# Cross-attention: two score groups issued side by side, and the third value product moved behind the next pair's values

**Trace summary.** One profiled execution on the slowest core, in us unless ns is written; L12 is line 12 of the kernel. 1 busy time (PEld: TensorE's weight loads), 2 busy tenths in 40 slices (PEclk: granted clock), 3 DMA queues, 4 the chain that ended last, 5 costly groups with the idle time before them and its releaser, 6 DMA issues. The chain is left out here.

```text
span 1646.9 us, 40014 instructions
## 1 busy us (share of the span) xinstructions
PE 1541.1 (94%) x12564; PEld 1402.8 (85%) x12565; DVE 1139.6 (69%) x2708; ACT 939.4 (57%) x2280; POOL 823.0 (50%) x760
## 2 busy tenths in 40 slices
PE   4789999999999999799999999999899889999995
PEld 3689999999999999689998989988888768888884
DVE  4877777877777777577777777778877674333453
ACT  3567777777777777344444444444356666654442
POOL 2578888887888887322222222222155663722221
PEclk8799999999999999799999999999999899999998
DMA  6111111111111112120000000000011432422453
GB/s 193 52 63 46 45 45 45 52 60 45 45 45 45 45 45 75 33 84 8 7 6 6 13 6 6 6 6 8 7 40 40 138 105 75 130 67 66 152 169 126
DMA packets 67669, 92.72 MB, mean 56 GB/s; under 512 B 7818, under 2 KB 56334, under 8 KB 67600
## 3 DMA queue, kind: packets, MB, share of 16 engines
q1 hardware_dynamic: 57904, 72.55, 14.6%
q0 software_dynamic: 6816, 16.86, 2.9%
q10 hardware_dynamic: 2880, 2.43, 0.4%
HBM read 59.67 MB, written 33.97 MB: 57 GB/s over the span
## 5 line engine op out<-in xcount | busy, mean ns | idle before, releaser
L1774 POOL TENSOR_TENSOR p<-p,rden 128x512 f32<-128x512 f32 x128 | 131.2, 1046 | 365.4 <-DVE rden L1628 365.3
L1114 POOL TENSOR_TENSOR t<-t 128x384 f32<-128x384 f32 x128 | 154.2, 1214 | 48.3 <-DVE t L921 48.2
L2140 DVE TENSOR_TENSOR hT_lo<-ring,hT_hi 128x512 fp32r<-128x512 f32 x78 | 53.9, 691 | 161.6 <-ACT hT_hi L2052 158.3
L2218 POOL DMA_INDIRECT ys_dram<-y_out,idx_at x78 | 77.8, 997 | 170.7 <-ACT y_out L2064 159.1
L667 PE MATMUL ring<-wa_lo,xT_hi 128*128 128x384 f32 (+2 forms) x320 | 125.6, 393 | 19.4 <-ACT qkT L819 13.9
L699 PEld LDWEIGHTS ring<-v,aT 128*128 128x128 f32 x1024 | 124.7, 194 | 2.1 <-DVE yT_lo L944 1.1
L699 PE MATMUL ring<-v,aT 128*128 128x65 f32 x1024 | 123.3, 274 | 1.2 <-ACT aT L798 0.9
L1517 ACT COPY pT<-ring 128x512 f32<-128x512 f32 x128 | 69.1, 592 | 96.3 <-PE ring L1409 96.2
L1120 POOL TENSOR_TENSOR f_sb<-var_y,pow_half 128x8 f32<-128x8 f32 x64 | 113.2, 1769 | 9.4 <-DVE var_y L951 9.4
L668 PE MATMUL ring<-wa_hi,xT_lo 128*128 128x384 f32 (+2 forms) x320 | 114.8, 359 | 0.0
L669 PE MATMUL ring<-wa_hi,xT_hi 128*128 128x384 f32 (+2 forms) x320 | 114.7, 358 | 0.0
(11 more groups left out here) (249 smaller groups left out, 5359.1 us busy)
## 6 DMA issues: line engine op xcount, KB each, us to landing
gate_all<-gate_dram SPq DMA_DIRECT2D x32, 512.0 KB
in<-xs_dram SPq DMA_DIRECT2D x78, 129.0 KB, 2.1
xs_dram<-zero_row SPq DMA_DIRECT2D x26, 258.0 KB, 4.3
pair<-ys_dram SPq DMA_DIRECT2D x20, 256.0 KB, 3.0
in<-in_ctx SPq DMA_DIRECT2D x16, 256.0 KB, 2.7
w_raw<-in_w SPq DMA_DIRECT2D x8, 512.0 KB, 5.6
x_sb<-in_x SPq DMA_DIRECT2D x1, 3840.0 KB, 19.9
xs_dram<-zero_row SPq DMA_DIRECT2D x26, 129.0 KB, 4.4
```

The source lines that it names most:

```text
L1114: nc.gpsimd.tensor_tensor(t1[j][:], t1[j][:], t2[j][:], ALU.add).then_inc(rope_added, 1)
L1774: nc.gpsimd.tensor_tensor(p_sb[i][:], p_sb[i][:], rden[:, i, :].rearrange("p (h o) -> p h o", o=1).to_broadcast([P, 4, P]), ALU.mult).then ...
```

**Starting point.**

- median of 3 runs: 1645.9 us (1643.19 to 1649.18)
- profiled execution: 1648.62 us, span 1646.9 us
- PE busy: 1541.1 us (94%)
- DVE busy: 1139.6 us (69%)
- ACT busy: 939.4 us (57%)
- POOL busy: 823.0 us (50%)

**Computes.**

```python
def xattn(query, key, value, w_q, w_k, w_v, w_o):   # HEADS 16, HEAD_DIM 64; query = layernorm(x), key = value = ctx
    q = (query @ w_q).reshape(B, Q, HEADS, HEAD_DIM).transpose(0, 2, 1, 3)
    k = (key @ w_k).reshape(B, Kl, HEADS, HEAD_DIM).transpose(0, 2, 1, 3)
    v = (value @ w_v).reshape(B, Kl, HEADS, HEAD_DIM).transpose(0, 2, 1, 3)
    scores = jnp.einsum('bhqd,bhkd->bhqk', q, k) * scale
    attn = jax.nn.softmax(scores, axis=-1)
    out = jnp.einsum('bhqk,bhkd->bhqd', attn, v)
    out = out.transpose(0, 2, 1, 3).reshape(B, Q, HEADS * HEAD_DIM)
    return out @ w_o
x = x + xattn(layernorm(x), ctx, ctx, ...)
```

**Change tried.** The PE issues `scores(1)` right behind `scores(0)` and `scores(3)` right behind `scores(2)`. It issues `attend(2)` behind the next pair's `project_v(0, 0)` and `project_v(1, 0)`, so that it is the turn's last job, with the next turn's `scores(0)` behind it. ACT takes that product behind the two value copies. DVE takes its low half in the next turn, between `softmax_in(0)` and `take_out(3)`. The job that stands four places behind `AV2` in the ring, and so takes its bank, was `trB3` and is now `q3`.

```diff
+    def filled_before(self, eng, it, name):
+
+        n = self.number(it, name)
+        eng.wait_ge(self.filled_sem, n if it.m is None else it.m * self.step + n)
+        return self.banks[(n - 1) % RING]
...
-               "rT", "trA2", "trB2", "k0", "rL", "k1", "AV2", "v00", "v10"]
+               "rT", "trA2", "trB2", "k0", "rL", "k1", "v00", "v10", "AV2"]
...
                 if it.cur:
                     scores(it, 0)
+                    scores(it, 1)
                 if it.prev:
                     turn_rows(it, 3)
...
                     project_out(it, 0)
                 if it.cur:
-                    scores(it, 1)
                     turn_rows(it, 0)
...
                 if it.cur:
                     scores(it, 2)
+                    scores(it, 3)
                     turn_rows(it, 1)
...
                 if it.cur:
                     attend(it, 1)
-                    scores(it, 3)
...
                 if it.nxt:
                     project_T(it, "k", 1)
-                if it.cur:
-                    attend(it, 2)
                 if it.nxt:
                     project_v(it, 0, 0)
                     project_v(it, 1, 0)
+                if it.cur:
+                    attend(it, 2)
...
                     expo(it, 3)
-                    take_out(it, 2)
                 if it.nxt:
                     take_v(it, 0, 0)
                     take_v(it, 1, 0)
+                if it.cur:
+                    take_out(it, 2)
...
             def take_low(it, name, hi, lo, hi_done, n, done):
-                bank = filled(dve, it, name)
+                bank = jobs.filled_before(dve, it, "trA3") if name == "AV2" else filled(dve, it, name)
...
-                take_low(it, f"AV{t}", hi, lo, oT_hi_done, 4 * it.b + (0 if t == 3 else t + 1), oT_done)
+                take_low(it, f"AV{t}", hi, lo, oT_hi_done, 4 * it.b + (t - 3 if t >= 2 else t + 1), oT_done)
...
                 if it.cur:
                     softmax_in(it, 0)
+                if it.prev:
+                    take_out(it, 2)
...
                 if it.cur:
                     sums(it, 3)
-                    take_out(it, 2)
```

**Estimate beforehand.** The PE was taken to set the cross-attention's pace. 1.1 + 0.25 - 0.2 = 1.15 us a turn over about 14 turns gave 16 us, taken as 15: 1661 us, between 1650 and 1668; slower 0.85.

**Effect.** Run time went up by 1.2%.

The changed kernel takes 1668.24 us (median of 4 runs, 1665.44 to 1669.33), the one before 1647.54 us (median of 4 runs, 1643.19 to 1649.59): slower by 20.7 us, a ratio of 1.0125 with a 95% interval of 1.0111 to 1.0139. That is the side that was forecast, and 0.24 us beyond the top of the range of 1650 to 1668 us, where the kernel's own runs lie 3.9 us apart. The profiled executions took 1648.62 us before and 1665.44 us after.

A forecast was written before the change was run, and what follows sets the result against it.

The forecast's parts named there:

- scores(1) taken out of the gap ahead of turn_rows(0): Cross-attention, ahead of the k product: scores(1)'s 1.1 us a turn are added before attend(3), while the 5.96 us stay.
- q3's bank: Cross-attention: q3 waits for the third product's bank, whose low half DVE takes only after softmax_in(0); adds 0.25 us.
- scores(3) beside scores(2): Cross-attention: joining these two score groups gives nothing, as the router's rows behind them are waited for anyway.
- The saved joint: Cross-attention, turn's end: the third product runs straight into the next scores, saving one joint, estimated 0.2 us a turn.

**Why the prediction was right about the loss and too low on its size.**

**The main cause.** The new order made the PE wait in the cross-attention at places where it had work before. The changed kernel issues `scores(1)` ahead of the fourth product `attend(3)`, so that it no longer fills the time in which the transposes of group 0 wait for POOL, and DVE frees the bank of the projection q3 late. A turn of 38.19 us became 39.49 us, and the kernel went from 1647.54 to 1668.24 us. With `scores(1)` put back and DVE taking the third product's low half ahead of `softmax_in(0)`, the kernel took 1647.56 us. The forecast, 1661 us, had these two largest terms; what it had wrong is the step that comes third here.

**scores(1) taken out of the gap ahead of turn_rows(0).** The prediction said that normalise(0) hangs on the fourth product through DVE's order, that scores(1) had filled that time, and that its 1.1 us would be added ahead while the 5.96 us from attend(3) to the k product stayed. They stayed, at 5.92 us. The reason was shown: with sums(0) alone put ahead of the fourth product's low half on DVE, the stretch fell to 4.75 us and the kernel took 1650.48 us. In the changed kernel DVE sat 3.50 us idle for the fourth product's high half with sums(0) behind it in its program, though the exponentials that sums(0) reads were done 3.25 us before that idle time ended. The Trainium skill, "PSUM — Partial Sum Buffer", section "Engine vs sequencer instructions", calls the queue of VectorE strict FIFO, and this trace agrees. The size was a little too high: joined to scores(0), scores(1) puts the transposes off by 1.99 - 1.09 = 0.90 us, not 1.1 us.

**q3's bank.** The prediction said that q3 would wait 0.25 us, since DVE frees the third product's bank only behind softmax_in(0). The mechanism was right. By the PE's starts q3 came 0.28 us late (4.60 us behind scores(0), and 4.32 us when the low half was taken ahead of softmax_in(0)), but attend(3) behind it came 0.40 us late (6.21 and 5.81 us). The 0.12 us between were lost behind the wait. Together the two terms were forecast at 1.35 us and measured at 1.29 us, so their errors cancelled, which is luck; it is not here that the forecast was too low. The prediction did not say that the second covers the first. With scores(1) put back alone the kernel still took 1667.0 us, because q3's weight load then waited 1.22 us for the bank in place of 0.32 us.

**scores(3) beside scores(2): the step that failed.** The prediction said that joining them gives nothing, since the router's rows behind them are waited for anyway. It did not follow what the join moves. turn_rows(1) comes later, ACT's copies of it come later, and they stand in front of the exponential of group 2. DVE needs that for its sums, and only behind them does it make the router's rows. scores(2) to the router's transposes grew from 7.45 to 7.68 us. With that exponential put ahead of the copies it was 7.44 us, and the kernel took 1664.11 us. With scores(3) put back in the kernel that already had the two edits above, the stretch was 7.45 us, and the kernel went from 1647.56 to 1643.87 us. So the join costs 0.23 us in a steady turn and, by the profiled cross-attention (611.81 and 608.39 us), some 3.4 us in all. Without it the time would have been about 1665 us, inside the range.

**The saved joint.** The estimate was 0.2 us a turn; the stretch that holds it fell from 9.17 to 8.97 us. With the third product's new place as the only thing left of the change on the PE, and its low half taken at the head of the turn on DVE, the kernel took 1643.87 us, 0.9981 (0.9967 to 0.9995) of the kernel before.

**The sum.** Predicted: 1.1 + 0.25 - 0.2 = 1.15 us over about 14 turns, 16 us, rounded down to 15 us. Measured: 0.90 + 0.39 + 0.23 - 0.20 = 1.32 us, less some hundredths in the other stretches, 1.30 us a turn. Of the 5.7 us between the forecast loss of 15 us and the measured 20.7 us, some 3.4 us are the join of scores(3). Rounding down took 1 us. The two large waits occur in 15 turns and not 14, as 15 of the 16 pairs have a pair before them, which is another 1.2 us. The tail, which the sum leaves out, grew by 0.8 us. Against these stands 0.06 us a turn by which the two large terms were put too high. The 1661 us were also built on a median of 1645.9 us for the kernel before, from three runs; with the fourth it is 1647.54 us. The range was too narrow for a sum that repeats 15 times, where 0.1 us in a turn moves it by 1.5 us.

**What to carry to other kernels.**

Before work is moved out of a gap on the busiest engine, look for the chain that runs beside it: where the next job's input comes just in time, the moved work is added to the time and not saved. An in-order helper engine should run what is ready ahead of what hangs on the busy engine's next product; here that order of two steps on DVE decided 17.8 us. The same holds on ACT, where two copies ahead of an exponential cost 0.24 us a turn. And when undoing one part of a change gives nothing back, try it together with the second wait before clearing it, since two waits in a row can cover each other.

**What the runs showed that I had not expected.**

Thirty-two score products side by side hold the PE for 1.99 us until the next group starts, two groups of sixteen apart for 1.09 us each, so a join of two like groups saves about 0.19 us by itself.

A wait on the PE costs more than the idle time in the profile's brackets. Attend(3) to the k product fell by 1.17 us when waits of 0.41 and 0.34 us in front of two groups of four transposes went away; by the PE's starts the two groups had lost 0.55 and 0.60 us. At q3 the first product started together with its weight load at 929.28 us, and the second 0.22 us later, where the others follow at 0.12 us. So it is safer to count from start to start than to add up the brackets.
